# Masked attention on eight cores: the order of the work up to the first values, the tiles masked on TensorE, and the place of a tiny term

## The diff under test

- Tiles 6 and 7 are masked on TensorE in place of 9 and 11, which go to VectorE; there are 15 such tiles as before.
- Adjacency steps 2 to 5 are loaded ahead of y's last chunks.
- The floors and powers are taken in 6 and 7 groups, not 8 and 9; the late squares of y come two steps later.
- ScalarE makes the bound's diagonal; the bound is taken from the floored sums, its product stands ahead of the turn of batch 1, and the second bound is one step earlier.
- The order of ScalarE and VectorE up to the first values is another; two products on zeros are left out.
- The tiny term is one product, copied to SBUF by ScalarE, and VectorE adds it to each bank ahead of the last tile.

```diff
@@ -44,20 +44,21 @@
 ACT_TILES = (0, 1, 2, 3, 4, 5, 8, 9, 10, 11) + tuple(range(EARLY_TILES, MT, 2))
 DVE_TILES = tuple(t for t in range(MT) if t not in ACT_TILES)
-FLOOR_GROUPS = ((0, 4), (4, 8), (8, 12), (12, 16), (16, 20), (20, 24), (24, 28), (28, 32))
+FLOOR_GROUPS = ((0, 4), (4, 8), (8, 16), (16, 20), (20, 24), (24, 32))
 SCALE_GROUPS = ((0, 2), (2, 4)) + FLOOR_GROUPS[1:]
 HALF = BATCH // 2
-WALL_TILES = (8, 9, 10, 11, 12, 14, 15, 17, 18, 20, 22, 24, 26, 28, 30)
+WALL_TILES = (6, 7, 8, 10, 12, 14, 15, 17, 18, 20, 22, 24, 26, 28, 30)
 WALL = 2.0 ** 36
 LAG = 1
-LATE_SQUARES = {4: (16, 18), 5: (18, 20), 6: (20, 22), 7: (22, 24), 8: (24, 26), 9: (26, 28), 10: (28, 30),
-                11: (30, 32)}
-FLOOR_STEPS = {6: 4, 8: 5, 10: 6, 12: 7}
-BOUND_STEP = 13
+LATE_SQUARES = {6: (16, 19), 7: (19, 21), 8: (21, 24), 9: (24, 26), 10: (26, 29), 11: (29, 32)}
+FLOOR_STEPS = {7: 3, 9: 4, 12: 5}
+BOUND_STEP = 12
+BOUND_TURN = 5
 DEV_STEPS = (22, 23)
+
 
 def build(nc, x, y, adj_t, out):
@@ -78,6 +79,7 @@
         ident = sb("ident", [P, P])
         tiny = sb("tiny", [P, P])
+        tiny_row = sb("tiny_row", [P, ACC_W])
         neg_half = sb("neg_half", [P, MT])
         warm = sb("warm", [P, BANK], f16)
@@ -148,12 +150,14 @@
         y_unit_dve = sem("y_unit_dve")
         y_unit_done, y_turned, y_hi_done, y_split = (sem("y_unit_done"), sem("y_turned"), sem("y_hi_done"),
                                                      sem("y_split"))
-        ymax_step, ymax_spread, ymax_done, y_scale_done = (sem("ymax_step"), sem("ymax_spread"), sem("ymax_done"),
+        ymax_reduced, ymax_diagonal, ymax_spread, ymax_done, y_scale_done = (sem("ymax_reduced"), sem("ymax_diagonal"), sem("ymax_spread"), sem("ymax_done"),
                                                            sem("y_scale_done"))
         y_rscale_done, out_scale_done = sem("y_rscale_done"), sem("out_scale_done")
         v_hi_done, v_ready = sem("v_hi_done"), sem("v_ready")
         ratio_done, summed_early, rescaled = sem("ratio_done"), sem("summed_early"), sem("rescaled")
         folded, total_done = sem("folded"), sem("total_done")
+        total_spread, tiny_row_done = sem("total_spread"), sem("tiny_row_done")
+        summed_late, tiny_added = sem("summed_late"), sem("tiny_added")
         scores_ready, exp_ready, masked = sem("scores_ready"), sem("exp_ready"), sem("masked")
         wall_ready, absent_done = sem("wall_ready"), sem("absent_done")
         hi_ready, lo_ready, summed, sums_ready = (sem("hi_ready"), sem("lo_ready"), sem("summed"),
@@ -191,11 +195,13 @@
             load_y(2)
             load_adj(0)
             load_adj(1)
-            load_y(3)
             load_adj(2)
             load_adj(3)
+            load_y(3)
+            load_adj(4)
+            load_adj(5)
             load_y(4)
-            for k in range(4, MT // ADJ_STEPS):
+            for k in range(6, MT // ADJ_STEPS):
                 load_adj(k)
             for i in range(NT // PER_BANK):
                 tiles = slice(i * PER_BANK, (i + 1) * PER_BANK)
@@ -262,27 +268,25 @@
             scale(0)
             y_scales(3)
             to_unit(2)
-            y_scales(4)
+            absences(6)
+            absences(7)
             to_unit(3)
             absences(8)
-            absences(9)
             absences(10)
+            y_scales(4)
+            to_unit(4)
+            absences(12)
             y_scales(5)
-            to_unit(4)
-            absences(11)
-            absences(12)
-            y_scales(6)
             to_unit(5)
-            fold(0)
             absences(14)
             absences(15)
-            y_scales(7)
-            to_unit(6)
+            fold(0)
             absences(17)
             fold(1)
+            y_scales(6)
+            to_unit(6)
             absences(18)
             scale(1)
-            y_scales(8)
             absences(20)
             fold(2)
             to_unit(7)
@@ -376,13 +380,20 @@
                 act.copy(yt_hi[:, cols], first_turned[i][:, 0:BW // 2]).then_inc(y_hi_done, 1)
                 y_squares(4 + 4 * i, 8 + 4 * i)
+            def y_diagonal(step):
+
+                act.wait_ge(ymax_reduced, step + 1)
+                act.activation(ymax_diag[:], ident[:], ACT.Copy, scale=ymax_p[:, 0:1]).then_inc(ymax_diagonal, 1)
+
             exp_scores(0)
+            act.wait_ge(consts_ready, 6)
+            y_diagonal(0)
             exp_scores(1)
-            exp_scores(2)
+            weights_hi(0)
             y_hi(1)
-            weights_hi(0)
             act.wait_ge(y_scale_done, 1)
             v_hi(0, 1)
+            exp_scores(2)
             weights_hi(1)
             v_hi(1, BATCH)
             for t in range(LAG + 2, MT):
@@ -391,6 +402,8 @@
                 weights_hi(t - LAG)
                 if s in LATE_SQUARES:
                     y_squares(*LATE_SQUARES[s])
+                if s == BOUND_STEP + 1:
+                    y_diagonal(1)
                 if s in DEV_STEPS:
                     deviations(NT - 2 + DEV_STEPS.index(s))
                 if s % BATCH == 0 and s // BATCH + 1 < BATCHES:
@@ -401,6 +414,8 @@
                     v_hi(s - 1, s - 1 + BATCH)
             for t in range(MT - LAG, MT):
                 weights_hi(t)
+            act.wait_ge(total_spread, 1)
+            act.copy(tiny_row[:], turned[:, 0:ACC_W]).then_inc(tiny_row_done, 1)
         @block.vector
         def _(dve):
@@ -432,13 +447,10 @@
                 dve.scalar_tensor_tensor(v[:, t0:t1, D + 1:VW], y_sb[:, t0:t1, :], scale_of(t0), v[:, t0:t1, 0:D],
                                          ALU.mult, ALU.subtract).then_inc(v_ready, 1)
-            def y_bound(t1, step):
-
-                squares_done(t1)
-                dve.tensor_reduce(ymax_p[:], sumsq_y[:, 0:t1], AX.X, ALU.max).then_inc(ymax_step, 1)
-                dve.wait_ge(ymax_step, 2 * step + 1)
-                dve.tensor_scalar(ymax_diag[:], ident[:], ymax_p[:, 0:1], Y_FLOOR, ALU.mult,
-                                  ALU.max).then_inc(ymax_step, 1)
+            def y_bound(t1):
+
+                dve.wait_ge(y_floored, [f1 >= t1 for _, f1 in FLOOR_GROUPS].index(True) + 1)
+                dve.tensor_reduce(ymax_p[:], floored_y[:, 0:t1], AX.X, ALU.max).then_inc(ymax_reduced, 1)
             def y_max(bank, step):
                 dve.wait_ge(ymax_spread, step + 1)
@@ -452,6 +464,17 @@
                     dve.wait_ge(summed, EARLY_TILES)
                 row_sums = sums[i][:, 0:PER_BANK * ACC_W].rearrange("p (j w) -> p j w", w=ACC_W)[:, :, 0:D]
                 dve.tensor_scalar(row_sums, row_sums, scale_ratio[:, 0:1], None, ALU.mult).then_inc(rescaled, 1)
+
+            def add_tiny(i):
+
+                dve.wait_ge(tiny_row_done, 1)
+                if i == 0:
+                    dve.wait_ge(summed_late, 1)
+                else:
+                    dve.wait_ge(summed, MT - 1)
+                row_sums = sums[i][:, 0:PER_BANK * ACC_W].rearrange("p (j w) -> p j w", w=ACC_W)
+                dve.tensor_tensor(row_sums, row_sums, tiny_row[:].unsqueeze(1).to_broadcast([P, PER_BANK, ACC_W]),
+                                  ALU.add).then_inc(tiny_added, 1)
             def mask(t):
                 if t in WALL_TILES:
@@ -509,31 +532,30 @@
             y_squares(8, 14)
             first_lo(1)
             y_squares(14, 16)
-            y_bound(EARLY_TILES, 0)
             y_floor(2)
+            y_bound(EARLY_TILES)
             mask(0)
             y_max(sums[0], 0)
+            mask(1)
+            weights_lo(0)
             y_lo(1)
-            weights_lo(0)
-            mask(1)
             v_lo(0, 1, 1)
-            y_floor(3)
+            weights_lo(1)
             mask(2)
-            weights_lo(1)
             v_lo(1, BATCH, 2)
             for t in range(LAG + 2, MT):
                 s = t - LAG + 2
                 mask(t)
-                if s == BOUND_STEP + 1:
+                weights_lo(t - LAG)
+                if s == BOUND_STEP + 2:
                     y_max(turned, 1)
-                weights_lo(t - LAG)
                 if s in LATE_SQUARES:
                     y_squares(*LATE_SQUARES[s])
                 if s in FLOOR_STEPS:
                     y_floor(FLOOR_STEPS[s])
                 if s == BOUND_STEP:
-                    y_bound(MT, 1)
-                if s == BOUND_STEP + 2:
+                    y_bound(MT)
+                if s == BOUND_STEP + 4:
                     dve.wait_ge(y_scale_done, 2)
                     dve.reciprocal(y_rscale[:], y_scale[:]).then_inc(y_rscale_done, 1)
                     dve.wait_ge(y_rscale_done, 1)
@@ -551,10 +573,14 @@
                 b = s // BATCH + 1
                 if s % BATCH == 0 and b < BATCHES:
                     y_lo(b)
-                if s % BATCH == 1:
+                if s % BATCH == 1 and s > BATCH + 1:
                     v_lo(s - 1, s - 1 + BATCH, s // BATCH + 2)
+                if s == BATCH + 2:
+                    v_lo(BATCH, 2 * BATCH, 3)
```

(48 more changed lines are left out.)

## What the kernel has to compute

```python
def l2norm(v):
    n = sqrt(sum(v * v, axis=-1, keepdims=True))
    return v / maximum(n, 1e-8)

h = maximum(layernorm(x), 0)                 # x: 4096 x 128
cos = l2norm(h) @ l2norm(y).T                # y: 4096 x 128
masked = cos + (1 - adj) * -1e10             # adj: 4096 x 4096 of zeros and ones
P = softmax(masked, axis=-1)
out = x + 0.5 * (P @ y) + 0.5 * h
```

## The kernel as it stood

| | |
|---|---|
| time, median of 3 runs | 72.93 us (72.79 to 73.04) |
| the profiled execution | 73.06 us, span of its slowest core 71.3 us |
| PE (TensorE) busy | 59.8 us, 84% of the span |
| DVE (VectorE) busy | 58.7 us, 82% |
| ACT (ScalarE) busy | 51.9 us, 73% |
| POOL (GpSimd) busy | 47.3 us, 66% |
| granted TensorE clock | 0.988 to 1.0 on the eight cores |
| chain that ended last | PE 59%, DVE 24%, issue 7%, DMA 4% |

### Its profile

The page is one execution under the profiler, slowest core; times in us unless marked ns, Lnnn a source line. Parts: engine busy times, 40 slices in busy tenths (PEclk is TensorE's granted clock), DMA queues, the critical chain, the costliest instruction groups (busy, mean ns, idle before and its releaser), DMA issues.

```text
span 71.3 us, 1631 instructions; the slowest of 8 cores (69.6 to 71.3 us)
## 1 busy us (share of the span) xinstructions
PE 59.8 (84%) x559; PEld 40.6 (57%) x559; DVE 58.7 (82%) x140; ACT 51.9 (73%) x133; POOL 47.3 (66%) x63
## 2 busy tenths in 40 slices
PE   0079999995998699979994899999999999999800
PEld 0033544533674486658663577686777866799700
DVE  0075859989999999999999969599989999996550
ACT  5139479867799799995962699949799999972000
POOL 5803947488956099999997999999963999100000
PEclk9999999999999999999999999999999999999999
DMA  0979999899999999999820000000000000000022
GB/s 8 274 189 289 389 285 182 269 326 402 386 315 345 345 345 352 303 343 326 310 78 0 0 5 0 0 9 0 0 0 0 0 0 9 0 0 0 5 75 72
DMA packets 3464, 11.11 MB, mean 156 GB/s; under 512 B 384, under 2 KB 640, under 8 KB 3456
## 3 DMA queue, kind: packets, MB, share of 16 engines
q1 hardware_dynamic: 3456, 11.01, 47.7%
HBM read 10.75 MB, written 0.26 MB: 154 GB/s over the span
## 4 chain that ended last, share of the span: by engine, by line
PE 59%; DVE 24%; issue 7%; DMA 4%; ACT 1%; DVEq 1%
PE scores L599 7%; PE sums L632 7%; PE scores L652 7%; PE sums L633 7%; PE sums L630 7%; DVE w_lo L469 7%; PE scores L602 7%; PE scores L605 7%; DVE scores L462 5%; DVE v L432 5%; DMA x_sb<-x 4%; PE scores L609 3%; PE turned L641 3%; DVE squares_y L410 2%; DVE yt_lo L428 2%
## 5 line engine op out<-in xcount | busy, mean ns | idle before, releaser
L630 PE MATMUL sums<-v,w_hi 128*128 128x129 f16 x128 | 23.4, 220 | 0.8 <-DVE v L432 0.8
L632 PE MATMUL sums<-v,w_hi 128*128 128x128 f16 x128 | 23.4, 222 | 0.0
L633 PE MATMUL sums<-v,w_lo 128*128 128x129 f16 x128 | 23.4, 218 | 0.0
L351 ACT ACTIVATE w_hi<-scores 128x512 f16<-128x512 f32 x32 | 19.1, 597 | 4.5 <-DVE scores L462 4.3
L469 DVE SCALAR_TENSOR_TENSOR w_lo<-scores,w_hi 128x512 f16<-128x512 f32 x32 | 21.7, 680 | 0.5
L340 ACT ACTIVATE scores<-scores 128x512 f32<-128x512 f32 x32 | 19.0, 597 | 0.0
L599 PE MATMUL scores<-xt_hi,yt_hi 128*128 128x512 f16 x32 | 12.2, 380 | 2.8 <-DVE w_lo L469 2.6
L630 PEld LDWEIGHTS sums<-v,w_hi 128*128 128x128 f16 x128 | 12.4, 96 | 3.7 <-issue 1.2
L632 PEld LDWEIGHTS sums<-v,w_hi 128*128 128x128 f16 x128 | 12.4, 97 | 2.6
L633 PEld LDWEIGHTS sums<-v,w_lo 128*128 128x128 f16 x128 | 12.7, 99 | 0.0
L605 PE MATMUL scores<-xt_hi,yt_lo 128*128 128x512 f16 x32 | 12.1, 379 | 0.0
(11 more groups left out here) (80 smaller groups left out, 81.4 us busy)
## 6 DMA issues: line engine op xcount, KB each, us to landing
adj<-adj_t SPq DMA_DIRECT2D x16, 512.0 KB, 17.5
y_sb<-y SPq DMA_DIRECT2D x3, 512.0 KB, 11.0
y_sb<-y SPq DMA_DIRECT2D x2, 256.0 KB, 4.2
x_sb<-x SPq DMA_DIRECT2D x1, 256.0 KB, 3.1
out<-result SPq DMA_DIRECT2D x2, 128.0 KB, 2.0
```

Source lines behind the costliest of these rows:

```text
L351: act.activation(w_hi[:, t % W_SLOTS, :], weights_of(t), ACT.Copy, scale=PSCALE).then_inc(hi_ready, 1)
L630: pe.matmul(bank[:, o:o + ACC_W], hi, high, start=(t == 0 and j % PER_BANK == 0), stop=False, skip_group_check=True)
L632: pe.matmul(bank[:, o:o + D], hi, low, start=False, stop=False, skip_group_check=True)
L633: return pe.matmul(bank[:, o:o + ACC_W], lo, high, start=False, stop=(t == MT - 1), skip_group_check=True)
```

## Timing with the edit

The edit saved 0.86% of the run time.

The kernel takes 72.29 us (72.14 to 72.39) where it took 72.89 us: a ratio of 0.9914, with an interval of 0.9888 to 0.994. It is faster by 0.6 us, clear of the noise, but not by the 1.7 us forecast; 72.29 us lies at the very upper end of the range of 70.1 to 72.3 us. The profiled execution took 72.14 us, its slowest core 70.4 us. Ratios are of fast runs alone: a few executions, one of the kernel before at 79.52 us among them, fell into a slower state of the chip and are left out of them.

A forecast was written before the change was run, and what follows sets the result against it. VectorE was taken to set the pace up to about 39 us, then TensorE to the end. Savings of 0.72 + 0.57 + 0.27 + 0.15 = 1.7 us gave 71.2 us, range 70.1 to 72.3.

The forecast's parts named there:

- VectorE sets the pace up to about 39 us: Up to about 39 us VectorE runs nearly without a gap; TensorE's waits of 2.6 and 0.8 us end on it.
- the first diagonal's 0.72 us: Ahead of the first bound: its diagonal goes to ScalarE, taking 0.72 us (12.50 to 13.22) out of VectorE's queue.
- the second diagonal's 0.57: At the second bound: its diagonal goes to ScalarE, taking 0.57 us (35.73 to 36.30) out of VectorE's queue.
- a wait of 0.27: VectorE's 0.27 us wait ahead of y's first turned batch should close, the bound being spread before that batch is turned.
- two floors' 0.15 us: On VectorE, ahead of the second bound: two floors fewer give perhaps 0.15 us.
- the first low values end near 16 us: VectorE's first low values, ended at 17.19, should end near 16 with the bound sooner; TensorE's 0.8 us wait goes too.
- the end stays as it was: At the end TensorE sheds two times 0.50 us, VectorE gets two additions of 0.35 us; the first bank ends unchanged.
- the trade of masked tiles: Up to tile 12 VectorE's masks stay eight; tiles 6 and 7 only trade places with 9 and 11.
- The way to slower: GpSimd's absences and scales come late, TensorE waits, the late addition costs 0.35 us: 73.6 us; slower was given 0.09.

## Afterwards

### Why the forecast had the side right and the size wrong

The forecast was 71.2 us, faster by 1.7; measured were 72.29 us, faster by 0.6. The main cause of the missing 1.1 us is that VectorE's wait for GpSimd, which the first bound's diagonal had carried in its duration, did not go with the diagonal: the floor that now stands in its place, ahead of the first bound, waits instead. With that floor moved behind the first mask, and no work taken away, the kernel took 71.23 us, 1.06 us less. The first maximum below is VectorE's reduction that ends the first bound; nothing can be added to the sums before it.

- **That VectorE sets the pace up to about 39 us** is borne out. Without GpSimd's eight additions of y's batches, and with VectorE's own work untouched, the kernel took 70.72 us, and TensorE waited 0.7 us for low weights in place of 1.6: sooner operations on VectorE reach the end.
- **That the first diagonal's 0.72 us leave VectorE's queue** is the step that failed. It read a duration as work. The diagonal (at 12.50, 0.80 us) began inside GpSimd's multiplication of batch 1 and ended with it. After the change a floor of eight columns, 0.16 us when nothing is in its way, took 0.94 us in the same place and ended with the same multiplication, at 13.36. The reduction, ScalarE's diagonal and TensorE's product for the bound stand behind it in a row. The first maximum stayed where it was (median 13.74 us before, 13.78 after), and on the slowest profiled core it came 0.37 us later; with the floor moved its median was 13.16. Moving the diagonals alone, in the kernel before, gave 0.3 us in place of 0.72 + 0.57. There the floor waited 0.83 us, but TensorE also still turned batch 1, which needs the same multiplication, ahead of the bound's product, and this held the first maximum.
- **That the second diagonal's 0.57, a wait of 0.27 and two floors' 0.15 us go behind the first maximum**, 1.0 us in all, is borne out in sum only. The stretch from there to the end of VectorE's last operation fell from 54.75 to 53.51 us, by 1.24, the late addition's cost included; 0.71 us of that lie ahead of the second bound's maximum, where the forecast had them all. The wait of 0.27 us closed, but one of 0.21 us for the bound's product is new, ahead of the first maximum; and at the second bound, too, a floor waited for GpSimd and took 0.60 us for 0.16. What each part brought was not measured. Moving the diagonals alone shortened the stretch by 0.3 us; that the order up to the first values and the earlier second bound hold a good part of the rest is likely, but not shown. The load order, the late squares and the fewer floors were not undone on their own either.
- **That the first low values end near 16 us, because the bound comes sooner**, failed in its reason: the bound did not come sooner. They ended at 16.74 us on the slowest core, 17.19 before, and at 16.1 us in the median, 16.9 before. The gain lies behind the first maximum, 2.34 us for 3.17, and 0.46 us of it is a wait for GpSimd that the forecast had not counted: the operation took 0.81 us beside a GpSimd multiplication before, and 0.35 after.
- **That the end stays as it was** missed by 0.27 us. Two additions on VectorE took 0.78 us together, near the 0.35 us each that was put for them, but the first waited 0.56 us for the last tile but one, and TensorE waited 0.34 us for it. With the term added by TensorE in the old order again the kernel took 72.03 us, and the stretch behind the first maximum 53.24 us for 53.51.
- **That the trade of masked tiles is neutral** held in the time: with the tiles masked on TensorE as before the change, the kernel took 72.19 us. In the trace the new tiles are 0.26 us better behind the first maximum (53.51 us for 53.77).
- **The way to slower**, through late absences and late scales on GpSimd and the late addition, came about only in its last part, the 0.27 us above: TensorE's waits of the kernel after list none for an absence.

With the wait ahead of the bound and the late addition both undone the kernel took 70.81 us, 1.48 us under the kernel after and a little under the forecast: the two account for what was missing. That it comes so near the forecast is partly luck. Counted from the end of GpSimd's multiplication, the first maximum then comes 0.6 us sooner than before the change (0.20 for 0.81), near the 0.72 us put for it, but the stretch behind it is 1.6 us shorter (53.15 for 54.75), where 1.0 us was put.

### What to carry to other kernels

Before a VectorE operation's duration is entered as a saving, lay GpSimd's timeline beside it: if it is longer than its like elsewhere and ends where a GpSimd operation ends, it is likely a wait, and what stands next can inherit it, as the floor did here (0.94 us for 0.16). Ask, too, which other engine waits for the same GpSimd operation: with only the diagonals moved, TensorE's turn held the bound. What helped was to put into such a stretch operations that ran at their usual time in it, the mask that reads PSUM (0.69 us) and the reduction (0.17 us), and the small floor behind them. An addition moved from TensorE to VectorE at the very end helps only if TensorE has other work meanwhile; here it stood idle for 0.34 us.

### What the runs showed of the hardware that was not expected

- Small operations paid as much as large ones: a floor of 8 columns went from 0.16 to 0.94 us and a square of 128 columns from 0.28 to 1.35 us, both ending with a GpSimd operation; low values of 512 columns took 0.74 to 1.79 us, the longest, in the kernel before, beside two GpSimd operations.
- GpSimd waits as well: with only the diagonals moved, an absence that elsewhere takes 0.62 us took 1.15 us behind low values that VectorE had started 0.07 us before it.
- Not all of GpSimd's time is in the way: in the kernel after its power on four columns ran from 11.21 to 12.22 us, and VectorE's square at 12.02 took its 0.28 us all the same.
